# Attention of one Trainium2 kernel: its loop of rounds written out on all engines

### Which function is being tuned?

```python
Q, K, V = (proj(Wq, bq), proj(Wk, bk), proj(Wv, bv))      # 16 heads of 16 features
logits = jnp.einsum('bhqd,bhkd->bhqk', Q, K) / scale
logits = logits * scale_matrix
attn = jax.nn.softmax(logits, axis=-1)
out = jnp.einsum('bhqk,bhkd->bhqd', attn, V) * (1.0 + yellow * eps_adaptive)
```

### What was edited?

The six rounds in the middle are no longer a loop: Python writes every round out, on all five programs. The round is then always a number, and the values that waits compare with and the addresses that depend on the round are constants. The order of the instructions and the data of each are the same.

```diff
-        def rounds(eng, body):
-            body(0)
-            with eng.Fori(1, ROUNDS - 1) as r:
+        def rounds(body):
+            for r in range(ROUNDS):
                 body(r)
-            body(ROUNDS - 1)
 
         def is_last(r, j, of=PAIRS - 1):
-            return isinstance(r, int) and RING * r + j >= of
+            return RING * r + j >= of
 
         def is_first(r, j):
-            return isinstance(r, int) and r == 0 and j == 0
+            return r == 0 and j == 0
...
-                    if isinstance(r, int) and s == HEADS:
+                    if s == HEADS:
                         gather(0)
...
-            half = HEADS // RING
-            body(0)
-            with sp.Fori(1, half) as r:
-                body(r)
-            body(half)
-            with sp.Fori(half + 1, ROUNDS - 1) as r:
-                body(r)
-            body(ROUNDS - 1)
+            rounds(body)
...
-            rounds(pool, body)
+            rounds(body)
...
-            rounds(act, body)
+            rounds(body)
...
-            rounds(dve, body)
+            rounds(body)
...
-            rounds(pe, body)
+            rounds(body)
```

### What does the profiler show before the change?

The page is one execution under the profiler, slowest core; times in us unless marked ns, Lnnn a source line. Parts: engine busy times, 40 slices in busy tenths (PEclk is TensorE's granted clock), DMA queues, the critical chain, the costliest instruction groups (busy, mean ns, idle before and its releaser), DMA issues. The chain is left out here.

```text
span 3678.8 us, 59374 instructions
## 1 busy us (share of the span) xinstructions
PE 3347.4 (91%) x20244; PEld 2159.6 (59%) x20245; DVE 2248.7 (61%) x3803; ACT 1631.3 (44%) x2064; POOL 433.0 (12%) x485
## 2 busy tenths in 40 slices
PE   6999999999999999969995999999999996399995
PEld 3533333333333333326765999999999986266663
DVE  4789989898989899925654444434444333055554
ACT  3277767676767677743331232222222322122223
POOL 1100000000000000002210111111111110522222
PEclk9799999999999999989997999999999996699998
DMA  3652111111211111030000000000000004322224
GB/s 141 165 117 35 30 31 30 31 30 33 53 31 30 31 30 30 4 125 0 1 1 26 5 4 3 4 4 4 4 3 4 4 5 176 113 42 45 45 45 117
DMA packets 95910, 149.95 MB, mean 41 GB/s; under 512 B 16608, under 2 KB 67040, under 8 KB 92256
## 3 DMA queue, kind: packets, MB, share of 16 engines
q1 hardware_dynamic: 82272, 129.46, 14.4%
q0 software_dynamic: 13440, 17.97, 2.9%
HBM read 99.53 MB, written 57.16 MB: 43 GB/s over the span
## 5 line engine op out<-in xcount | busy, mean ns | idle before, releaser
L537 DVE TENSOR_REDUCE top<-scores 128x1 f32<-128x512 f32 (+1 forms) x2080 | 1278.9, 675 | 156.9 <-PE scores L589 152.7
L517 ACT ACTIVATE probs<-scoresT 128x1024 f32<-128x1024 f32 x1024 | 995.2, 1021 | 380.3 <-PE scoresT L607 377.9
L589 PE MATMUL scores<-kst,qst 48*128 48x512 f32 (+1 forms) x2080 | 795.0, 465 | 46.1 <-DVE top L537 10.8
L589 PEld LDWEIGHTS scores<-kst,qst 48*128 48x128 f32 x2080 | 365.5, 192 | 731.8 <-DVE top L537 683.9
L607 PE MATMUL scoresT<-qst,kst 49*128 49x512 f32 x2048 | 622.7, 436 | 21.6 <-issue 19.2
L621 PE MATMUL outT<-probs,vstage 128*32 128x512 f32 x4096 | 560.1, 619 | 0.2
L607 PEld LDWEIGHTS scoresT<-qst,kst 49*128 49x128 f32 x2048 | 306.3, 190 | 53.2 <-issue 23.2
L469 POOL COPY vstage<-values 128x272 f32 (+1 forms) x32 | 13.7, 429 | 1364.6 <-PE outT L621 1364.5
L1202 DVE COPY attn<-B 128x1024 f32<-128x1024 f32 x32 | 39.2, 1225 | 208.9 <-PE B L1327 208.9
L621 PEld LDWEIGHTS outT<-probs,vstage 128*32 128x32 f32 x4096 | 81.3, 109 | 133.1 <-issue 129.2
L1746 POOL DMA_INDIRECT total_out<-m_y,m_x x72 | 111.8, 1552 | 334.2 <-DVE m_y L1808 322.4
(11 more groups left out here) (277 smaller groups left out, 5114.9 us busy)
## 6 DMA issues: line engine op xcount, KB each, us to landing
kst<-k_parts SPq DMA_DIRECT2D x192, 128.0 KB, 4.2
qst<-q_parts SPq DMA_DIRECT2D x192, 64.0 KB, 3.6
sorted_x<-in_pad SPq DMA_DIRECT2D x1, 9360.0 KB, 45.2
m_x<-sorted_x SPq DMA_DIRECT2D x72, 130.0 KB, 2.0
q_parts<-probs SPq DMA_DIRECT2D x16, 512.0 KB, 4.4
k_parts<-probs SPq DMA_DIRECT2D x16, 512.0 KB, 4.9
e_w<-in_L_ffn_W SPq DMA_DIRECT2D x2, 4096.0 KB, 21.5
xs<-in_L_attn_x SPq DMA_DIRECT2D x2, 2048.0 KB, 12.5
```

Of the source, the lines that this page charges most:

```text
L517: nc.scalar.activation(probs[:, kt % RING, 1024 * half:1024 * half + 1024], scoresT[:, half], ACT.Exp).then_inc(p_ready, 1)
L537: v.reduce_max(top[:, par, c, n + (cols.start > 0), copy:copy + 1], scores[:, max_bank(k), cols], AX.X).then_inc(m_used, 1)
L589: nc.tensor.matmul(scores[:, max_bank(k), cols], qst[rows, j % RING, P * c:P * c + P], kst[rows, j % RING, 512 * n + cols.start:512 * n + ...
```

### How fast was the old version?

| what | before |
|---|---|
| time, median of 3 | 3676.3 us |
| lowest to highest | 3670.55 to 3680.51 us |
| the profiled execution: its time | 3680.96 us |
| the profiled execution: its span in the trace | 3678.8 us |
| TensorE busy | 3347.4 us (91%) |
| VectorE busy | 2248.7 us (61%) |
| ScalarE busy | 1631.3 us (44%) |
| transfers of instructions, two queues | 110 packets, 1.80 MB, and 88 packets, 0.72 MB |

### Faster or slower?

Run time went down by 0.98%.

Written out, the kernel takes 3638.32 us (median of 4, 3637.76 to 3641.65) against 3674.75 us before, on the same chip (median of 4, 3670.55 to 3680.51). The ratio is 0.9902, with a 95% interval of 0.9885 to 0.9919: 36 us less.

A forecast was written before the change was run, and what follows sets the result against it. TensorE was taken to bound attention, busy 41.63 of 43 us. Removing five jumps' stalls and slow stretches saves 45.6 us: 3676.3 - 45.6 = 3630.7, predicted as 3631 us, range 3616 to 3648.

The forecast's parts named there:

- The main cause: At the attention loop's five jumps back, TensorE stalls for instructions, some 3.6 us each, then about 5 us of half speed.
- The loop's turns as the place of the gain: In attention, the 23 intervals between value-copy marks fall from 1050.0 us to 1004.4, at 43.67 us each.
- the registers' arithmetic: In the loop away from its ends, it costs almost nothing: pairs are 0.1 us longer at most.
- The clock's part: After TensorE's stall at a jump the clock falls, mean 0.64 over 19 us, costing about 5 us per jump.
- The other engines only follow it there: At the loop's turns the 45.6 us lie on TensorE's path; other engines only follow, so later stages begin that much earlier.
- The size of the total: Over the whole kernel, 45.6 us saved: 3676.3 - 45.6 = 3630.7 us.
- Instructions falling behind in straight code: In written-out attention, late transfers stall TensorE 8.6 us in each of 24 pairs, giving about 3837 us; chance of slower 0.05.

### Why was the prediction right in its cause, and what it got wrong?

**The main cause.** When the loop turns, TensorE and VectorE each stand still until the instructions at the loop's head have been brought in, and after that TensorE runs for a while at half clock. Written out there is no jump, and the stretch between two marks that are 23 pairs apart fell from 1050.03 to 1004.62 us. That it is the fetch at the jump, and not the registers or the computed waits, was shown by a kernel that keeps every loop and only announces the jumps on TensorE, VectorE, ScalarE and GpSimd at the head of each round: it took 3646.23 us, 31.5 us less than the kernel before on the same chip. The trace of the kernel before fits: within each of TensorE's five standstills at a jump one packet of instructions arrives on the queue that serves it. The Trainium skill (Runtime: NRT & Kernel Launch, Instruction fetch mechanics) states that a taken branch whose target isn't in the window of loaded pages has to wait for a fetch of the target's page. The traces agree, with standstills of up to 4.2 us at TensorE's jumps before, and of 0.5 us at most once they were announced. The Trainium skill (Advanced Engine Details and Errata, Control Flow Timing) gives about 108 ns for a compare and branch. With TensorE's loop alone kept, five jumps made it stand 18.9 us, so a jump back measured far more here than that figure.

**The loop's turns as the place of the gain: right.** The prediction took the 23 intervals at the pace of the written-out last round, 1004.4 us; they took 1004.62. It put the registers' arithmetic at almost nothing, 0.1 us a pair at most: with all loops kept and their jumps announced, the 18 intervals without a jump were 1.7 us over that pace together.

**The clock's part: right.** It held that a stall of TensorE brings the slow stretch behind it. Five stalls put into the written-out kernel with no jump, 2.6 us each and 13.1 us together, added 28.7 us between the same marks, and the granted clock was 0.50 of full speed (1.2 of 2.4 GHz) in the 8 us behind the first of them.

**"The other engines only follow it there": wrong.** This is the step that failed. Each engine jumps with its own program, and the jump of VectorE is felt on its own once TensorE has none. Before, the 23 intervals took 45.6 us more than 1004.4; with TensorE alone written out, 22.0 of them were still there, and the time fell by 17.0 us only. VectorE stood for 2.1 to 2.4 us at four of its jumps, TensorE waited for it, and in four of five turns the clock fell again, to a mean of 0.73 to 0.82 over 19 us. With VectorE written out as well, 2.7 us were left and the time was 33.2 us under before; ScalarE, GpSimd and the queue that issues the transfers still had their loops there, and TensorE waited for ScalarE 0.7 us at the longest. The step did no harm to the sum, since the change wrote out every program.

The other way round, TensorE's jumps alone are enough for the whole cost: with TensorE alone left in a loop the time was 3676.83 us, no different from before (ratio 0.998 to 1.0015), so what the engines' jumps cost one by one doesn't add up. Of a turn's cost the prediction gave 3.6 us to standing and about 5 us to half speed. With TensorE alone in a loop the trace shows 18.9 us of standing and 12.6 us besides in five turns, where the trace of before has 19.2 and 26.4: the standing is the same, and the slow stretch cost half as much. Whether the other engines' jumps lengthen it, or executions differ by as much, one trace of each can't show; that the two kernels take the same time speaks for the second.

**The size of the total: too large by 9 us.** The prediction took 45.6 us off the median, and the median fell by 36.4 us (3674.75 to 3638.32). The 45.6 us are the term that was mis-sized. It came out between the two traces (45.4 us), but it was read from a single execution of 3680.96 us, 6.2 us slower than the median of 3674.75 that it was set against later. The other seven kernels say that a usual execution loses less at the jumps: what the trace of each still has above 1004.4 us and what its time saved against the kernel before add up to 32.7 to 39.0 us (0.2 and 36.4 for all written out), which is an estimate, since each adds one trace to a median. The two profiled executions differ by 42.2 us. The last 3 us lie outside the loop: the first of the 23 intervals begins 1.2 us later after the change (363.82 against 362.65), and from the last copy of the values to the end it is 2137.5 us (3637.0 - 1499.51) where it was 2135.2 (3678.8 - 1543.61). The change doesn't touch those later stages, and in the eight traces of this study they took 2135.2 to 2142.3 us, so 2.3 us are not put down to it.

**Instructions falling behind in straight code: did not happen.** TensorE has no wait for "issue" in the written-out attention, and the transfers of instructions fell from 198 packets (2.52 MB) to 138 (1.86 MB).

### What carries over to other kernels?

A long loop body is worth writing out when the profile shows an engine waiting for "issue" once per turn; count the intervals between marks, since the slow clock behind a standstill can cost as much again (28.7 us for 13.1 us of standing). Do it on every engine that the busiest one waits for: on TensorE alone it brought 17.0 us, on TensorE and VectorE 33.2. Where the code would grow too long, announcing the jumps on four engines brought 31.5 us with the loops kept, and writing all out 36.4.

### What did the runs show of the hardware?

The written-out program needs fewer transfers of instructions than the loop. Writing out TensorE alone took the first queue from 110 packets to 89 and left the second at 88; leaving only TensorE in a loop did the reverse, 110 and 49. So TensorE's five jumps account for 21 packets, about four a jump; that these are code ahead of the jump brought in for nothing and the head brought in again is my reading, not something that a run shows. With TensorE's jump announced most of them are still there (106 packets on the first queue), and only the standing is gone.

Standing still for some 2 us does not always lower the clock. With TensorE alone written out, one turn kept a mean granted clock of 1.00 around VectorE's jump and cost 1.9 us, and the four others cost 4.6 to 5.6. How far the executions of a kernel scatter isn't explained by standing alone: the ten with TensorE alone in a loop lie within 26.1 us, the ten with five stalls of 2.6 us and no jump within 7.5, and the four of the kernel after within 3.9. Within a kernel the time goes with the mean granted clock of the whole execution: with TensorE alone in a loop the fastest, 3661.37 us, has 0.954 and the slowest, 3687.44 us, 0.945.
